# Reordering turns, pattern steps, GpSimd passes and the last experts' adds and loads in a two-layer perceiver kernel

**Trace summary.** The page is one execution under the profiler, slowest core; times in us unless marked ns, Lnnn a source line. Parts: engine busy times, 40 slices in busy tenths (PEclk is TensorE's granted clock), DMA queues, the critical chain, the costliest instruction groups (busy, mean ns, idle before and its releaser), DMA issues.

```text
span 523.2 us, 12097 instructions
## 1 busy us (share of the span) xinstructions
PE 434.6 (83%) x4250; PEld 333.1 (64%) x4250; DVE 383.8 (73%) x1207; ACT 288.8 (55%) x776; POOL 216.5 (41%) x324
## 2 busy tenths in 40 slices
PE   4997774999999984799999999956567669788796
PEld 4665674868888863476666666533457538668684
DVE  5487857497977867599898989876357474779663
ACT  2563552787878722578777877833655326140232
POOL 4695443234334231456655665440004120148440
PEclk9998986799999997899999999987698769699999
DMA  9934430004223210001110030000012100017421
GB/s 235 276 90 115 120 83 9 0 14 151 101 80 112 82 68 0 20 24 43 43 42 15 26 100 3 2 2 0 0 33 53 41 1 1 1 32 257 120 62 40
DMA packets 46160, 32.67 MB, mean 62 GB/s; under 512 B 12866, under 2 KB 42096, under 8 KB 46112
## 3 DMA queue, kind: packets, MB, share of 16 engines
q1 hardware_dynamic: 44880, 31.28, 21.0%
q0 software_dynamic: 512, 0.56, 0.3%
q10 hardware_dynamic: 720, 0.20, 0.2%
HBM read 29.28 MB, written 3.31 MB: 62 GB/s over the span
## 4 chain that ended last, share of the span: by engine, by line
PE 45%; DVE 19%; ACT 14%; issue 10%; POOL 10%; DMA 1%; POOLq 0%; SPq 0%; DVEq 0%; ACTq 0%
PE bank L1252 7%; PE bank L418 6%; ACT r L1777 3%; PE bank L1361 2%; POOL r L765 2%; ACT r L1739 2%; DVE h L863 2%; PE bank L1610 2%; PE bank L1332 2%; PE bank L924 2%; ACT r L1811 2%; PE bank L1582 2%; DVE stats L840 2%; PE bank L902 1%; POOL rstd L592 1%
## 5 line engine op out<-in xcount | busy, mean ns | idle before, releaser
L1777 ACT ACTIVATE r<-r,e_min 128x257 f32<-128x257 f32 x128 | 63.3, 498 | 5.0 <-DVE e_min L2135 4.8
L418 PE MATMUL bank<-parts 128*128 128x512 f32 x240 | 62.4, 415 | 1.2 <-DVE r L2254 0.7
L418 PEld LDWEIGHTS bank<-parts 128*128 128x128 f32 x240 | 47.4, 201 | 13.8 <-ACT r L1739 1.8
L1739 ACT ACTIVATE r<-bank,b_now 128x512 f32<-128x512 f32 x64 | 44.4, 696 | 15.4 <-PE bank L418 15.3
L2135 DVE CUSTOM_DVE_ANT_0 r<-bank,r 128x257 f32<-128x257 f32 x128 | 46.8, 421 | 2.1 <-PE bank L1348 1.0
L592 POOL TENSOR_TENSOR rstd<-var_eps,minus_half 128x4 f32<-128x4 f32 (+1 forms) x14 | 16.9, 1211 | 62.1 <-DVE var_eps L850 50.9
L765 POOL TENSOR_SCALAR r<-r 128x257 f32<-128x257 int32 x32 | 35.8, 1119 | 0.0
L1361 PE MATMUL bank<-ident,r 128*128 128x128 f32 x256 | 34.4, 279 | 0.0
L782 POOL TENSOR_TENSOR aT<-e_inv,same_q 128x128 f32<-128x128 f32 x32 | 12.8, 399 | 46.1 <-DVE e_inv L2142 46.0
L872 PE MATMUL bank<-ident,h 128*128 128x128 f32 x40 | 10.6, 417 | 24.2 <-DVE h L863 24.1
L1647 ACT ACTIVATE hT<-bank 128x512 f32<-128x512 f32 x14 | 8.5, 610 | 37.2 <-PE bank L872 35.8
(11 more groups left out here) (428 smaller groups left out, 1245.8 us busy)
## 6 DMA issues: line engine op xcount, KB each, us to landing
r<-in_mask_Bx1x1xS_ik SPq DMA_DIRECT2D x8, 514.0 KB, 3.6
r<-in_ctx SPq DMA_DIRECT2D x8, 512.0 KB, 7.5
w<-in_L_ffn_w SPq DMA_DIRECT2D x16, 256.0 KB, 4.0
r<-token_weights SPq DMA_DIRECT2D x8, 512.0 KB, 3.8
ctxT<-slot_rows SPq DMA_DIRECT2D x6, 512.0 KB, 6.6
r<-in_mask_BxSxS_ik SPq DMA_DIRECT2D x2, 514.0 KB, 6.3
values_by_token<-kT SPq DMA_DIRECT2D x4, 256.0 KB, 2.5
r<-values_by_token SPq DMA_DIRECT2D x16, 64.0 KB, 2.3
```

Source lines behind the costliest of these rows:

```text
L418: i = nc.tensor.matmul(out, w1_part(slot, w)[:, cols_].bitcast(fp32r), gx(x_part(a), g).bitcast(fp32r), start=n == 0, stop=n == 2)
L1739: nc.scalar.activation(hidden(slot)[:, c, g * GW:(g + 1) * GW], bank[n % 4][:, :], ACT.Gelu, bias=b1_now[:, slot, c:c + 1]).then_inc(sem(" ...
L1777: i = nc.scalar.activation(e_probs[b][:, g, :], e_probs[b][:, g, :], ACT.Exp, bias=e_min[:, n:n + 1], scale=-1.0, accum_out=e_sum[:, n:n + 1])
```

**Starting point.**

- median of 3 runs: 529.48 us (524.06, 529.48, 529.68)
- profiled execution, its own time: 524.89 us
- its span in the trace: 523.2 us
- PE / DVE / ACT / POOL busy: 83% / 73% / 55% / 41%
- chain that ended last: PE 45%, DVE 19%, ACT 14%, issue 10%, POOL 10%
- granted TensorE clock, mean: 0.922

**Task.**

```python
x = x + L0_xattn(layernorm(x), ctx, ctx, mask)      # b
x = x + L0_attn(layernorm(x))                       # c: 16 heads, softmax over 32 keys
x = x + L0_ffn(layernorm(x))                        # d: top 2 of 8 experts, gelu, rotation, mix
x = x + L1_xattn(layernorm(x), ctx, ctx, mask)      # e
x = x + L1_attn(layernorm(x))                       # f
x = x + L1_ffn(layernorm(x))                        # g

def pattention(x, K, V):
    a = jax.nn.softmax(128 ** -0.5 * jnp.einsum('btc,nc->btn', x, K), axis=-1)
    return jnp.einsum('btn,nc->btc', a, V)

# f, L1_attn
h = layer_norm(x)
k, q, v = pattention(h, kK, kV), pattention(h, qK, qV), pattention(h, vK, vV)   # 128 patterns each
o = causal_sdpa(to_heads(q), to_heads(k), to_heads(v))
x = pattention(o, pK, pV) + x_in
x = pattention(layer_norm(x), fK, fV) + x                                       # 512 patterns

# g, L1_ffn, capacity 256 tokens an expert
for e in range(8):
    tok, slot = jnp.nonzero(top_ids == e, size=CAPACITY, fill_value=(N, 0))
    a, b = x_pad[tok] @ W[e], x_pad[tok] @ V[e]
    y = a * (b * jax.nn.sigmoid(b)) @ W_out[e]
    out = out.at[tok].add(y * probs_pad[tok, slot][:, None])
```

**Change tried.**

- Both self attentions: the turns of the second half's probabilities come ahead of the first half's averages; the first half's turns go banks 1, 2, 3, 0 and only bank 0 waits for the values; the second half is turned head group by head group.
- Stage c: the second group's normalised tokens are turned ahead of the first group's head scores, and DVE makes the second group's keys after one head group instead of two.
- Stage f: the second group is turned between the first group's pattern scores (the same in the last pattern layer); a semaphore stands behind each of the three pattern passes; keys and queries of group 0 come ahead of group 1's turned patterns on TensorE, DVE and ScalarE; group 0 of the second layer norm is normalised ahead of group 1's statistics.
- GpSimd: the splits in d, the clears in f and the adds of the residual in f wait until DVE's normalising passes are done.
- Stage g: DVE adds expert 0's first half ahead of expert 2's one-hot patterns; the weights of expert 4 are loaded ahead of the wait for the scattered rows; the last expert's down product stands between the two halves of the combination before it.

```diff
--- before.py
+++ after.py
@@ -562,8 +562,9 @@
             for e in range(DENSE, NE):
-                sp.wait_ge(*nth("g_w1_split", 2 * (e - 1)))
-                load_gated(e, e % 2)
+                if e != STORED:
+                    sp.wait_ge(*nth("g_w1_split", 2 * (e - 1)))
+                    load_gated(e, e % 2)
@@ -573,6 +574,8 @@
                     load_gated_out(DENSE, DENSE % 2)
+                    sp.wait_ge(*nth("g_w1_split", 2 * (STORED - 1)))
+                    load_gated(STORED, STORED % 2)
@@ -741,6 +744,7 @@
+            gp.wait_ge(*nth("d_h", GROUPS))
@@ -799,6 +803,7 @@
                 pool_rstd(gp, "f", g, 2)
+            gp.wait_ge(*nth("f_normed", GROUPS))
@@ -808,9 +813,8 @@
                 pool_rstd(gp, "f2", g, 1)
-            for g in range(GROUPS):
...
-                gp.wait_ge(sem("f_x2"), g + 1)
+            gp.wait_ge(*nth("f2_h", GROUPS))
+            for g in range(GROUPS):
@@ -905,13 +909,26 @@
+        TURNS = ((1, 2, 3, 0), (0, 1, 2, 3))
...
-            pe.wait_ge(*nth(ph + "_exp", HG * (g + 1)))
-            for j in range(TPG):
+            if g == 0:
+                pe.wait_ge(*nth(ph + "_exp", HG))
+                for j in TURNS[0]:
+                    if j == 0:
+                        pe.wait_ge(*nth(ph + "_v", GROUPS))
+                    for a in range(HG):
+                        i = nc.tensor.transpose(group_bank(0, j)[:, a * P:(a + 1) * P], probs(0)[:, a, j, :], ident[:, :])
+                    i.then_inc(sem(ph + "_pT"), 1)
+            else:
+                pe.wait_ge(*nth(ph + "_shifted", GROUPS * HG))
                 for a in range(HG):
-                    i = nc.tensor.transpose(group_bank(g, j)[:, a * P:(a + 1) * P], probs(g)[:, a, j, :], ident[:, :])
-                i.then_inc(sem(ph + "_pT"), 1)
+                    pe.wait_ge(*nth(ph + "_exp", HG + a + 1))
+                    for j in TURNS[1]:
+                        i = nc.tensor.transpose(group_bank(1, j)[:, a * P:(a + 1) * P], probs(1)[:, a, j, :], ident[:, :])
+                        if a == HG - 1:
+                            i.then_inc(sem(ph + "_pT"), 1)
@@ -935,10 +952,9 @@
-            pe.wait_ge(*nth(ph + "_v", GROUPS))
             pe_turn_probs(pe, ph, 0)
+            pe_turn_probs(pe, ph, 1)
             pe_head_averages(pe, ph, 0)
-            pe_turn_probs(pe, ph, 1)
@@ -953,7 +969,7 @@
                                             ALU.subtract).then_inc(sem(ph + "_shifted"), 1)
-                    if g == 0 and a == 1:
+                    if g == 0 and a == (0 if ph == "c" else 1):
@@ -973,8 +989,9 @@
-        def act_turned(a_, ph, g, j):
-            a_.wait_ge(*nth(ph + "_pT", g * TPG + j + 1))
+        def act_turned(a_, ph, g, n):
+            a_.wait_ge(*nth(ph + "_pT", g * TPG + n + 1))
+            j = TURNS[g][n]
@@ -1028,9 +1045,9 @@
-        def dve_accumulate(v, ph, e):
...
-            for g in range(GROUPS):
+        def dve_accumulate(v, ph, e, groups=range(GROUPS)):
...
+            for g in groups:
@@ -1199,8 +1216,8 @@
             pe_horner(2)
+            c_turn(1)
             pe_head_scores(pe, "c", 0, False)
-            c_turn(1)
@@ -1421,19 +1438,20 @@
             i.then_inc(sem("f_wT_p"), 1)
-            for g in range(GROUPS):
-                pe_transpose_group(pe, g, h, 1, [("f_h", g + 1)]).then_inc(sem("f_hT_p"), 1)
+            pe_transpose_group(pe, 0, h, 1, [("f_h", 1)]).then_inc(sem("f_hT_p"), 1)
             pe.wait_ge(*nth("f_wT", 2))
-            for g in range(GROUPS):
...
-                pe.wait_ge(*nth("f_hT", g + 1))
-                for j in range(TPG):
-                    t = g * TPG + j
-                    nc.tensor.matmul(group_bank(g, j)[:, 0:3 * D], hT[:, t * P:(t + 1) * P], w_bT[:, 0:3, :].rearrange("p i n -> p (i n)"),
-                                     start=True, stop=True).then_inc(sem("f3_scores"), 1)
-            for g in range(GROUPS):
-                pe.wait_ge(sem("f_patterns"), g + 1)
+            pe.wait_ge(*nth("f_hT", 1))
+            for t in range(TILES):
+                if t == 2:
+                    pe_transpose_group(pe, 1, h, 1, [("f_h", 2)]).then_inc(sem("f_hT_p"), 1)
+                if t == TPG:
+                    pe.wait_ge(*nth("f_hT", 2))
+                nc.tensor.matmul(group_bank(t // TPG, t % TPG)[:, 0:3 * D], hT[:, t * P:(t + 1) * P], w_bT[:, 0:3, :].rearrange("p i n -> p (i n)"),
+                                 start=True, stop=True).then_inc(sem("f3_scores"), 1)
...
+            def f_turn_patterns(g):
                 for k in range(3):
+                    pe.wait_ge(*nth("f_patterns", 3 * g + k + 1))
@@ -1452,8 +1470,10 @@
+            f_turn_patterns(0)
...
             pe_head_scores(pe, "f", 0, True)
+            f_turn_patterns(1)
@@ -1476,13 +1496,14 @@
                 i.then_inc(sem("fp_out"), 1)
-            for g in range(GROUPS):
-                pe_transpose_group(pe, g, h, 1, [("f2_h", g + 1)]).then_inc(sem("f2_hT_p"), 1)
-            for g in range(GROUPS):
-                pe.wait_ge(*nth("f2_hT", g + 1))
-                for j in range(TPG):
-                    t = g * TPG + j
-                    nc.tensor.matmul(group_bank(g, j)[:, :], hT[:, t * P:(t + 1) * P], f_kT, start=True, stop=True).then_inc(sem("ff_scores"), 1)
+            pe_transpose_group(pe, 0, h, 1, [("f2_h", 1)]).then_inc(sem("f2_hT_p"), 1)
+            pe.wait_ge(*nth("f2_hT", 1))
+            for t in range(TILES):
+                if t == 2:
+                    pe_transpose_group(pe, 1, h, 1, [("f2_h", 2)]).then_inc(sem("f2_hT_p"), 1)
+                if t == TPG:
+                    pe.wait_ge(*nth("f2_hT", 2))
+                nc.tensor.matmul(group_bank(t // TPG, t % TPG)[:, :], hT[:, t * P:(t + 1) * P], f_kT, start=True, stop=True).then_inc(sem("ff_scores"), 1)
@@ -1598,13 +1619,13 @@
-            def combine(i):
+            def combine(i, groups=range(GROUPS)):
...
                     pe.wait_ge(*nth("g_w_tokenT", GROUPS))
-                for g in range(GROUPS):
+                for g in groups:
@@ -1626,11 +1647,14 @@
                 slots_up(i_)
-                if i_:
-                    combine(i_ - 1)
                 if i_ + 1 < NE - DENSE:
+                    if i_:
+                        combine(i_ - 1)
                     turn_slots(i_ + 1)
-                slots_down(i_)
+                    slots_down(i_)
+            combine(NE - DENSE - 2, range(1))
+            slots_down(NE - DENSE - 1)
+            combine(NE - DENSE - 2, range(1, GROUPS))
@@ -1706,11 +1730,11 @@
             c_keys_queries_out(0)
+            out_of_bank(bproj_row[:, :], bank[5][:, 0:P], ("b_w_p", 3), "b_w")
             out_of_bank(gx(hT, 1), group_bank(1, 0)[:, :], ("c_hT_p", 2), "c_hT")
-            out_of_bank(bproj_row[:, :], bank[5][:, 0:P], ("b_w_p", 3), "b_w")
             c_keys_queries_out(1)
+            out_of_bank(v_tokens(0), bank[7][:, :], ("c_kv_p", 5), "c_v")
             act_exp(a_, "c", 0, 0)
-            out_of_bank(v_tokens(0), bank[7][:, :], ("c_kv_p", 5), "c_v")
@@ -1803,28 +1827,35 @@
                 out_of_bank(gx(hT, g), group_bank(g, 1)[:, :], ("f_hT_p", g + 1), "f_hT")
-            for g in range(GROUPS):
+            def f_pattern_exps(g, tiles):
                 a_.wait_ge(*nth("f3_max", g + 1))
-                for j in range(TPG):
+                for j in tiles:
...
                                                  bias=f_nmax[:, k, t:t + 1], scale=D ** -0.5, accum_out=f_sum[:, k, t:t + 1])
-                i.then_inc(sem("f3_exp"), 1)
-            def f_patterns_out(g):
-                for k, (dst, name) in enumerate(((hT, "f_qkT"), (aT, "f_qkT"), (oT, "f_vT"))):
+                    if j == TPG - 1:
+                        i.then_inc(sem("f3_exp"), 1)
...
+            def f_patterns_out(g, kinds):
+                for k in kinds:
+                    dst, name = ((hT, "f_qkT"), (aT, "f_qkT"), (oT, "f_vT"))[k]
...
-            f_patterns_out(0)
+            f_pattern_exps(0, range(TPG))
+            f_pattern_exps(1, range(2))
+            f_patterns_out(0, range(2))
+            f_pattern_exps(1, range(2, TPG))
+            f_patterns_out(0, range(2, 3))
...
             nc.scalar.activation(w_values[:, :].rearrange("p (h d a) -> p h d a", h=HPG, a=HG), w_v[:, 2, :].rearrange("p (a h d) -> p h d a", a=HG, h=HPG), ACT.Copy)
-            f_patterns_out(1)
+            f_patterns_out(1, range(3))
+            act_exp(a_, "f", 0, 0)
             f_keys_queries_out(1)
-            act_exp(a_, "f", 0, 0)
@@ -2180,24 +2211,26 @@
                 for t in tiles:
+                    v.wait_ge(*nth("f3_scores", t + 1))
...
             for g in range(GROUPS):
-                v.wait_ge(*nth("f3_scores", TPG * (g + 1)))
...
                              lambda t: group_bank(t // TPG, t % TPG)[:, 0:3 * D].rearrange("p (k n) -> p k n", k=3), "f3_max")
-            for g in range(GROUPS):
+            def normalise_patterns(g):
...
                 for k in range(3):
```

(17 more changed lines are left out.)

**Effect.** The kernel now needs 3.1% less time.

The changed kernel took 511.24 us (median of 4 runs, 506.62 to 513.72) against 526.90 us (4 runs, 524.06 to 529.68): ratio 0.9686, 95% interval 0.9616 to 0.9755. Run again beside other kernels it took 516.09 us (511.11 to 520.73) against 528.31 us: 0.9711, interval 0.9632 to 0.9791. Medians and ranges in this text count every execution, while the ratios leave out those that fell in a slower state, which are the 520.73 us here and the 517.83 us in the last experiment. The profiled execution took 506.62 us, with a span of 504.9 us against 523.2 us.

A forecast was written before the change was run, and what follows sets the result against it. No engine is full where the change acts; waits between DVE, TensorE and ScalarE set the end. Gains summed to 22 us, less some 10%, giving 509 us, range 502 to 517 us.

The forecast's parts named there:

- stage f's start: Start of stage f, largest term: earlier first maxima, then exponents no longer holding up group 0; 9 us in all.
- First step: Stage f's start: with the clear later and group 1's turn moved in between, first maxima near 357.5 instead of 362.5 us: 5 us.
- Second step: Stage f's start: group 0's turns, keys and scores run among group 1's exponents instead of behind all 48: 4 us.
- Attentions: Stages c and f: second half's turns and their copies leave the path between the two averages; about 3.5 and 2 us.
- Second layer norm of f: Stage f: normalising loses the contention, 3.03 to about 1.1 us, and group 0's scores and maxima start earlier: 4 us.
- Stage d: The normalising pass of stage d gains 1 us.
- Stage g: Expert 4's earlier weights 1 us, order of adds 0.5, last down product hiding one half combination 1; 2.5 us.
- The last down product between two combinations: Stage g: the last down product hides one half combination: 1 us.
- The earlier weights: Stage g: expert 4's weights come before they are needed, so GpSimd's split no longer holds TensorE: 1 us.
- The reordered adds: Stage g: the changed order of adds gains 0.5 us.
- The discount of some 10%: Taken off the 22 us sum for new collisions of moved GpSimd passes and for exponents held up by copies.
- the collisions that it named: New collisions of the moved GpSimd passes, covered with exponents held up by copies by taking off some 10%.

The follow-up runs named there:

- the last experiment: The changed kernel with the load of expert 4's weights again behind the wait for the scattered rows; 509.92 us (508.88 to 517.83), ratio 0.9658.

**Why the prediction was right.**

**The main cause: stage f's start.** The prediction gave it 9 of 22 us. Half of what the two traces save is there: TensorE starts group 0's head scores 9.4 us earlier, counted from f's first add (35.8 us before, 26.4 after). The kernel before with this part of the change alone took 519.84 us against 529.21, ratio 0.9812 (0.9775 to 0.9849), where the whole change has 0.9686 (0.9616 to 0.9755). In its own trace 2 us are given back behind it, between the head scores and the output layer; whether by group 1's patterns, which are now turned between the two groups' head scores, or by the lower clock there (0.89 against 0.94), isn't shown.

**First step, maxima 5 us earlier: measured 4.3.** The chain was read rightly: group 0's scores stood in TensorE's queue behind a turn that waited for DVE, and DVE's pass took 3.75 us because GpSimd cleared a buffer beside it, 1.11 us without. But the two cures overlap. With GpSimd's waits taken out of the changed kernel the pass took 3.75 us again and the maxima came only 0.8 us later. So most of the step, some 3.5 us, is there without the waits: it belongs to the new place of the turn and to maxima that are taken tile by tile, which weren't tried apart. The Trainium skill, "SBUF — State Buffer", section "SBUF: two separate sides", says that a VectorE instruction in a 2-port mode and a GpSimd instruction shut each other out of a shared port pair; the trace agrees, 2.6 us more beside a clear of 3.7 us, though which mode the pass ran in no trace shows.

**Second step, 4 us from the order of exponents and keys: measured 5.1, with a part that wasn't counted.** With group 1's patterns put back ahead of group 0's keys the head scores started 2.5 us later, not 5.1. The other 2.6 us between that kernel and the one before are a semaphore for each of the three normalising passes, 1.2 us (TensorE starts after 0.70 us instead of 1.91), and 1.4 us of clock: its turns ran faster (12 in 1.86 instead of 2.82 us), as did the products behind them. At the clock of the kernel before the order would be worth some 3.9 us, an estimate from these numbers, close to the counted 4. The prediction hadn't priced the semaphore.

**Attentions, 3.5 and 2 us for turning the second half's probabilities ahead of the first averages: the terms most mis-sized.** Stage c became 2.7 us shorter, but the 3.5 us rested on turns of 3.23 us in one trace. With the same instructions in c, the kernel with only stage f's start changed took 1.97 us for these turns and 22.9 us for c instead of 24.1. So 1.2 us were the clock of one execution, not the cost of the order. With the turns put back in their old order the kernel took 516.56 us, and c and f lasted about 1.8 and 1.6 us more than the mean of the traces with the new order, 1.3 and 0.5 us more than those that had a like clock there. In f none of it is left in the two traces: from the head scores to the output layer it was 27.9 us before and 28.0 after.

**Second layer norm of f, 4 us: measured 2.9.** The pass shrank from 3.0 to 1.1 us as said, but with GpSimd's add put back beside it only 0.3 us came back. What is left is group 0's earlier normalising and scores, by the traces; it wasn't tried alone.

**Stage d, 1 us: measured 1.3.** Here nothing hides the pass. It takes 2.46 us beside GpSimd's split and 1.12 without, and with the wait taken out d's first product came 1.3 us later.

**Stage g, 2.5 us: measured 0.6.** The last down product between two combinations gives 0.7 of the 1 us counted: from the last expert's first products to the end it is 8.5 to 8.6 us in all six traces with the new order and 9.3 in both with the old. The earlier weights give nothing: expert 4 indeed no longer waits for the split, but the split now runs beside DVE's one-hot patterns, which take 2.42 us instead of 1.41, and these hold expert 3. With the load put back g took 77.48 us, with it 77.46 in the best trace and up to 80.0 in others. The reordered adds give nothing either: expert 2's products start 44.8 us into g before and after. DVE's own sequence of one-hots and adds seems to set that, and its sum didn't change; they weren't tried alone.

**The sum.** 22 us were counted, 18.3 appear in the two traces, 15.7 in the medians. The discount of some 10% hit the time, 509 against 511.24, partly by luck: the collisions that it named were there, in g, but the larger errors were terms that overlap and a term taken from a slow stretch of one trace. Beyond it, 1.2 us came unpredicted in the products of f's output layer, where the granted clock was 0.50 before and 1.00 after (3.62 against 2.04 us).

**What to carry over.**

A collision of two engines costs its full stretch only where nothing else is ready: 1.3 us of 1.3 in d, 0.8 of 2.6 at f's start. If the same change also gives the waiting engine other work, don't add the two gains. Moving a transfer earlier moves the work that it releases too, so ask what that will run beside. Before a gain is read from one stretch of one trace, see which clock TensorE had there.

**What the runs showed of the hardware.**

The same program on the same inputs differs by 11 us between two traces (504.9 and 516.1 us), and much of the difference is made in stretches where TensorE's granted clock falls from 2.4 to 1.2 GHz for a part of the time in one trace and for less in the other. Behind the waits at the end of stage d, the clock over two stretches of 10 us in stage e was 0.83 and 1.00 in one execution, 0.74 and 0.75 in the other; the row of d and e is 3.8 us longer there, and 3.4 us of it arise between the same two DVE instructions of this stretch (at 207.63 and 221.07 us in the first trace, 210.51 and 227.32 in the second). The Trainium skill, "TensorE: Matmul & The Clock Gate", section "What's actually happening", says that the number of matmuls run at the low level varies from run to run for the same kernel; these traces agree. For a change of this kind it means that timings of three rounds settled 0.3 to 0.8% here (the half widths of the intervals) and no less, and that parts worth 1 to 2 us are told from the traces, stage by stage, and there only between stretches of a like clock.

GpSimd work doesn't slow every DVE instruction. Beside GpSimd's adds of 2.49 us DVE's maxima from PSUM kept their 0.69 us, while normalising passes from SBUF took up to 3.4 times as long, and a split's subtraction from SBUF (stage d) 1.65 instead of 0.69 us beside a split on GpSimd.
